# A LoRA merge inside an attention layer: other places and PSUM banks for its 33 tiles, its factors in one step

## The chip, the cores and the metric

One NeuronCore of a Trainium2 chip runs the whole program. The metric is the device time of one execution in microseconds.

## The reference

A macaron stack of two layers on 2048 tokens of width 512: feed-forward, attention, feed-forward, twice. The attention of the first layer is a convolution over three taps, 16 heads of 64 in blocks of 128 tokens, and two projections. The feed-forward of the second layer carries LoRA factors of rank 16 on its three weights:

```python
def _matmul_lora(x, w, a, b, scale=1.0):
    out = jnp.einsum('bsd,hd->bsh', x, w)
    out = out + jnp.einsum('bsr,hr->bsh', jnp.einsum('bsd,rd->bsr', x, a), b) * scale
    return out
...
gate = _matmul_lora(x, gate_w, gate_a, gate_b)
up = _matmul_lora(x, up_w, up_a, up_b)
hidden = jax.nn.silu(gate) * up
out = _matmul_lora(hidden, down_w, down_a, down_b)
```

The kernel does not run the factors beside the weights: it adds their product to the weights once, w + b a, and stores the merged weights in HBM for the two later passes. This merge is what the change touches.

## The kernel before, in words

The program runs five phases: a pass of the first feed-forward, the first attention ("a0"), two passes of feed-forward, the second attention, and a last pass. The merge lives inside a0, where the memory of the feed-forward's hidden tiles is free.

**The merge.** Three weights in 11 tiles each make 33 tiles, in the order gate, up, down of tile 0, of tile 1, and so on (`MERGE_TILES`). A tile's way: SyncE loads it raw into one of six slots (`merge_traffic`, L1705); TensorE forms the product of the factors in a PSUM bank (`MergeTensor.product`, L1743: four matmuls at L1757 for gate and up, one at L1754 for down, with a contraction of 48 rows, at rows 0 of the array for gate and down, at 64 for up); VectorE adds it to the slot (`merge_vector`, L1791, addition at L1797); SyncE stores the slot. The load of tile u + 3 is issued behind the store of tile u. A product waits until the merge of the tile before is done when it goes to the same bank as that, and else until the merge of the tile two before is (L1748 to L1751).

**The factors.** Each is split on the chip into a high part and a rest, in 12 pieces: ScalarE makes a high part (L1776), VectorE the stacked piece (L1786). Products of tiles 0 to 5 need up to 8 pieces, later ones up to 12 (`parts_needed`, L1661).

**The attention around it.** a0 runs over eight sequences, each of four units of heads (c = 0 to 3). A step (i, c) works on several sequences at once, ahead and behind, and every engine has the same loop with its own share (`attn0_loop`, L554; `step` at L838 for TensorE, L937 for ScalarE, L1042 for VectorE). TensorE's share of a step, in order: query/key projections of unit c + 3 (first half), the turning of the probabilities of unit c by transposes, **place 0** of merges, the second half of the projections, a part of the output projection (c = 2), scores of unit c + 2, tokens of sequence i + 2 (c = 2, 3) or a convolution of sequence i + 1 (c = 0), **place 1**, the weighting of unit c - 1, values, a second convolution (c = 0, 1) or projection (c = 2), the join of unit c - 2, **place 2**. VectorE has its merges at places that answer to these; its own order in a step is turned copies, place 0, sums and reciprocals, mask, token rests, maxima, place 1, output rests, place 2. In the steps with i = -1 most of this does not exist yet; the merge begins there.

**Tables.** `MERGES` (L651) says how many tiles each step has at its places 0, 1 and 2. `FACTORS_AT` (L664) says which factor pieces are made where: place 0 of ScalarE and VectorE stands behind the first convolution of a step, place 1 behind the second.

**Banks.** Scores have banks 0 and 1, turned probabilities 2 and 3, the weighting 4, projections and values 5, the join 6 (it accumulates over four steps), and 7 is shared by tokens, convolution and the output projection. `merge_bank` (L672) gives the tiles up to and with step (0, 0) banks 4 and 6 in turn, those of step (0, 1) bank 6, and the later 14 bank 7. At place 2 a product in bank 7 waits until the bank's last user has been read (L683 to L689: token rests, a residual or convolution rests on VectorE). Tokens, convolution, weighting, join and output projection call `merge.settle` (L1737), which waits until every product issued so far has been merged.

Of the kernel before, what the change touches and what calls it, by code (L numbers as in the profile page):

```python
# [15 lines left out]
QT = SEQ // P  # L16
# [446 lines left out]
C_UNITS = PAIRS // UPAIRS  # L463
# [106 lines left out]
def exists(i):  # L570

    return not isinstance(i, int) or 0 <= i < NSEQ
# [69 lines left out]
def attn0_first_tokens_tensor(pe, s, M, C, ps):  # L642

    for t in range(QT):
        pe.wait_ge(s.xn, t + 1)
        for k in range(KD):
# [1 line left out]
        last.then_inc(s.t_done, 1)  # L648


MERGES = {(-1, 0): (0, 0, 2), (-1, 1): (2, 0, 2), (-1, 2): (1, 0, 2), (-1, 3): (1, 0, 2), (0, 0): (1, 1, 2),  # L651
          (0, 1): (1, 0, 2), (0, 2): (0, 0, 1), (0, 3): (1, 0, 1), (1, 0): (1, 0, 1), (1, 1): (1, 0, 1),
          (1, 2): (0, 0, 1), (1, 3): (1, 0, 1), (2, 0): (1, 0, 1), (2, 1): (1, 0, 1)}


def merges_at(i, c, place):

    if not isinstance(i, int) or (i, c) not in MERGES:
        return range(0)
    first = sum(sum(n) for at, n in MERGES.items() if at < (i, c)) + sum(MERGES[i, c][:place])  # L660
    return range(first, first + MERGES[i, c][place])


FACTORS_AT = {(-1, 0, 0): range(0, 6), (-1, 0, 1): range(6, 8), (-1, 1, 1): range(8, 12)}  # L664


def factors_at(i, c, place):

    return FACTORS_AT.get((i, c, place), range(0)) if isinstance(i, int) else range(0)


def merge_bank(u):  # L672

    two = sum(sum(n) for at, n in MERGES.items() if at <= (0, 0))
    one = sum(sum(n) for at, n in MERGES.items() if at <= (0, 1))
    return (4 if u % 2 else 6) if u < two else 6 if u < one else 7


def attn0_tensor(pe, s, M, C, ps, merge, transposes, gate_up):

    def merges(i, c, place):
        for u in merges_at(i, c, place):
            if merge_bank(u) == 7 and place == 2:  # L683
                if c == 2:
                    pe.wait_ge(*((s.res, QT * i) if i else (s.xT_lo, QT * 2 + 1)))
                elif c == 3:
                    pe.wait_ge(s.xT_lo, QT * (i + 3))
                else:
                    pe.wait_ge(s.conv_lo, 3 * (i + 1) + c + 2)  # L689
            merge.product(u, merge_bank(u))  # L690

    def product(out, pairs):

        n = len(pairs)
        for j, (left, right) in enumerate(pairs):
            for q, (a, b) in enumerate(PASSES):
                last = pe.matmul(out, left(a), right(b), start=(j == 0 and q == 0), stop=(j == n - 1 and q == 2))  # L697
        return last

    def cols(at, n):  # L700
        u, c = divmod(at, D)
        return lambda part: M.w[u][part][:, c:c + n]

    def after_tokens(i, t):
        pe.wait_ge(s.xT_lo, QT * i + t + 1)

    def after_conv(i, n):
        pe.wait_ge(s.conv_lo, 3 * i + n + 1)
# [4 lines left out]
    def after_project(i, t):  # L713
        pe.wait_ge(s.res, QT * i + t + 1)

    def tokens(i, t):
        pe.wait_ge(s.xn, QT * i + t + 1)
        if isinstance(i, int):
            merge.settle()
        if t == 0 and exists(i - 3):  # L720
            after_project(i - 3, 0)
        elif t == 0 and exists(i - 1):
            after_conv(i - 1, 2)
        elif t and exists(i - 3):
            after_project(i - 3, 1)
        elif t:
            after_tokens(i, 0)
        for k in range(KD):
            last = pe.transpose(ps[:, 7, k * P:(k + 1) * P], M.xn[:, t, k * P:(k + 1) * P], C.ident[:, :])
        last.then_inc(s.t_done, 1)  # L730

    def convolve(i, n):
        if isinstance(i, int):
            merge.settle()
        if n == 0:
            after_tokens(i, 1)
        else:
            after_conv(i, n - 1)
        product(ps[:, 7, 0:SEQ],
                [(cols(CONV_AT + (tap * KD + k) * 3 * W0 + n * W0, W0),  # L740
                  lambda part, tap=tap, k=k: M.xT[part][:, k, tap:tap + SEQ])
                 for tap in range(TAPS) for k in range(KD)]).then_inc(s.conv_done, 1)
# [77 lines left out]
            last.then_inc(s.wo_done, 1)  # L820

    def project(i, t):
        if isinstance(i, int):
            merge.settle()
        if t and exists(i + 3):
            after_tokens(i + 3, 0)
        elif t:
            after_project(i, 0)
        else:
            pe.wait_ge(s.att_lo, i + 1)  # L830
            if exists(i + 2):
                after_conv(i + 2, 2)
            else:
                after_project(i - 1, 1)
        product(ps[:, 7, :], [(lambda part: M.att[part][:, t * P:(t + 1) * P], cols(PROJ_AT, D))])\
            .then_inc(s.out_done, 1)

    def step(i, c):  # L838
# [3 lines left out]
        if exists(i):  # L842
            turn(i, c)
        merges(i, c, 0)
        if exists(n):
            queries_keys(n, UPAIRS * u + 1)
        if c == 2 and exists(i - 1):
            project(i - 1, 0)
# [3 lines left out]
        if c == 2 and exists(i + 2) and not first_tokens(i + 2):  # L852
            tokens(i + 2, 0)
        if c == 3 and exists(i + 2) and not first_tokens(i + 2):
            tokens(i + 2, 1)
        if c == 0 and exists(i + 1):
            convolve(i + 1, 0)
        merges(i, c, 1)
        n, u = unit_of(i, c - 1)
        if exists(n):  # L860
# [4 lines left out]
        if c < 2 and exists(i + 1):  # L865
            convolve(i + 1, c + 1)
        if c == 2 and exists(i - 1):
            project(i - 1, 1)
        n, u = unit_of(i, c - 2)
        if exists(n):  # L870
            join(n, u)
        merges(i, c, 2)
        if isinstance(i, int) and (i, c) == (NSEQ - 1, 2):
            pe.wait_ge(s.s_read, C_UNITS * NSEQ)
# [102 lines left out]
def attn0_vector(dve, s, M, C, X, ps, factor, merge, statistics, normalised, token_rests_of, hidden):  # L977
# [64 lines left out]
    def step(i, c):  # L1042
# [7 lines left out]
        for m in merges_at(i, c, 0):  # L1050
            merge(m, merge_bank(m))
# [1001 lines left out]
```

## Time and profile before

| | us |
|---|---|
| median of 3 runs (lowest to highest) | 2322.44 (2320.49 to 2323.71) |
| the profiled execution | 2323.77 |
| its span, first to last instruction | 2322.0 |
| first and last merge on VectorE | 412.7 and 571.4 |

The span is what the trace covers; the profiled execution's own time is 1.8 us longer, for what lies around it. All times in rows count from the span's start. Engines in rows: PE is TensorE's matmuls (PEld its weight loads), DVE VectorE, ACT ScalarE, POOL GpSimd, SP SyncE. PEclk is the granted TensorE clock as a share of 2.4 GHz. A name such as L1757 is the line of the kernel.

### The profile page before, as it was taken

What the parts mean: (1) busy time and instruction counts of PE and PEld (TensorE: products, weight loads), DVE (VectorE), ACT (ScalarE), POOL (GpSimd) and SP (SyncE); (2) the same over time, 40 slices, a digit from 0 to 9 for tenths busy, and PEclk for the clock granted to TensorE, in tenths of its full rate; (3) what the DMA queues carried; (4) which work ended last, traced back from release to release, by engine and by line L of the source; (5) the groups of instructions that cost most, each with busy time, mean ns of one, the idle gap of its engine ahead of it and who ended that gap; (6) DMA issues with size and microseconds to landing.
All of it is one profiled execution on the core that took longest, in us unless ns stands there. A gap on an engine that the chain in (4) does not pass through costs nothing.

```text
span 2322.0 us, 35837 instructions
## 1 busy us (share of the span) xinstructions
PE 2233.3 (96%) x13843; PEld 1854.5 (80%) x13843; DVE 1024.4 (44%) x2542; ACT 721.1 (31%) x1560; POOL 767.7 (33%) x670
## 2 busy tenths in 40 slices
PE   6999999899999899999999999989999998999999
PEld 5888887787888688888888888878777786888887
DVE  2333243566656623323332232368777775232221
ACT  1112111344545312211111111146666663112111
POOL 5500042233444770001720001447666667600000
PEclk9999999899999999999999999999999999999999
DMA  5200012322000130000310000200000002200000
GB/s 157 79 0 0 0 48 80 119 95 62 1 0 1 51 97 1 1 0 23 95 34 1 0 0 14 59 1 2 2 3 2 2 2 62 77 19 19 0 18 19
DMA packets 40085, 72.22 MB, mean 31 GB/s; under 512 B 5360, under 2 KB 7152, under 8 KB 39952
## 3 DMA queue, kind: packets, MB, share of 16 engines
q1 hardware_dynamic: 38368, 67.24, 9.9%
q10 hardware_dynamic: 1584, 3.15, 0.4%
q8 instruction: 91, 1.49, 0.3%
q14 instruction: 42, 0.34, 0.0%
HBM read 57.72 MB, written 12.65 MB: 30 GB/s over the span
## 4 chain that ended last, share of the span: by engine, by line
PE 85%; DVE 7%; issue 3%; ACT 2%; POOL 2%; DMA 0%; SPq 0%; DVEq 0%; POOLq 0%; ACTq 0%
PE ps L227 41%; PE ps L244 20%; PE ps L697 7%; PE ps L1308 4%; PE ps L1346 3%; PE ps L1331 2%; PE ps L1317 2%; PE ps L1362 2%; PE ps L212 1%; DVE sb_a_p L1566 1%; PE ps L1379 1%; PE ps L775 1%; DVE sb_a_sums L1018 1%; POOL sb_a_p L623 1%; PE ps L803 1%
## 5 line engine op out<-in xcount | busy, mean ns | idle before, releaser
L227 PE MATMUL ps<-sb_ffn_xT_hi,sb_ffn_gate_hi 128*128 128x512 f32 (+1 forms) x704 | 275.7, 392 | 2.8 <-DVE sb_ffn_xT_lo L348 2.8
L244 PE MATMUL ps<-sb_ffn_down_hi,sb_ffn_hT_hi 128*128 128x512 f32 (+1 forms) x704 | 276.4, 393 | 0.0
L227 PE MATMUL ps<-sb_ffn_xT_hi,sb_ffn_gate_lo 128*128 128x512 f32 (+1 forms) x704 | 275.3, 391 | 0.0
L227 PE MATMUL ps<-sb_ffn_xT_lo,sb_ffn_gate_hi 128*128 128x512 f32 (+1 forms) x704 | 275.1, 391 | 0.0
L227 PE MATMUL ps<-sb_ffn_xT_lo,sb_ffn_up_hi 128*128 128x512 f32 (+1 forms) x704 | 274.4, 390 | 0.0
L227 PE MATMUL ps<-sb_ffn_xT_hi,sb_ffn_up_hi 128*128 128x512 f32 (+1 forms) x704 | 274.2, 390 | 0.0
L227 PE MATMUL ps<-sb_ffn_xT_hi,sb_ffn_up_lo 128*128 128x512 f32 (+1 forms) x704 | 274.2, 390 | 0.0
L244 PE MATMUL ps<-sb_ffn_down_hi,sb_ffn_hT_lo 128*128 128x512 f32 (+1 forms) x704 | 274.2, 389 | 0.0
L244 PE MATMUL ps<-sb_ffn_down_lo,sb_ffn_hT_hi 128*128 128x512 f32 (+1 forms) x704 | 274.1, 389 | 0.0
L302 ACT ACTIVATE sb_ffn_hT_hi<-sb_ffn_act 128x512 fp32r<-128x512 f32 (+1 forms) x176 | 111.2, 632 | 523.8 <-DVE sb_ffn_act L361 523.8
L361 DVE SCALAR_TENSOR_TENSOR sb_ffn_act<-ps,sb_ffn_act 128x512 f32<-128x512 f32 (+1 forms) x88 | 60.8, 691 | 431.1 <-PE ps L227 431.1
L361 DVE SCALAR_TENSOR_TENSOR sb_ffn_act<-ps,sb_ffn_au,sb_ffn_act 128x512 f32<-128x512 f32 (+1 forms) x88 | 66.0, 750 | 389.5 <-PE ps L227 388.0
L162 POOL TENSOR_SCALAR sb_ffn_var_eps<-sb_ffn_mv 128x4 f32<-128x4 f32 x16 | 3.2, 199 | 696.5 <-DVE sb_ffn_mv L329 696.1
L364 DVE TENSOR_TENSOR sb_ffn_hT_lo<-sb_ffn_act,sb_ffn_hT_hi 128x512 fp32r<-128x512 f32 (+1 forms) x176 | 137.3, 780 | 122.8 <-ACT sb_ffn_hT_hi L302 122.8
L1258 POOL TENSOR_TENSOR sb_a_p<-sb_a_p,sb_a_recip 128x512 f32<-128x512 f32 (+1 forms) x128 | 185.4, 1470 | 2.6 <-DVE sb_a_recip L1581 2.6
L227 PEld LDWEIGHTS ps<-sb_ffn_xT_hi,sb_ffn_gate_hi 128*128 128x128 f32 (+1 forms) x704 | 131.0, 186 | 33.1 <-DVE sb_ffn_xT_lo L348 3.4
L227 PEld LDWEIGHTS ps<-sb_ffn_xT_hi,sb_ffn_gate_lo 128*128 128x128 f32 (+1 forms) x704 | 131.0, 186 | 30.0
L227 PEld LDWEIGHTS ps<-sb_ffn_xT_lo,sb_ffn_gate_hi 128*128 128x128 f32 (+1 forms) x704 | 131.1, 186 | 29.2
L244 PEld LDWEIGHTS ps<-sb_ffn_down_hi,sb_ffn_hT_lo 128*128 128x128 f32 (+1 forms) x704 | 132.2, 188 | 27.7
L227 PEld LDWEIGHTS ps<-sb_ffn_xT_hi,sb_ffn_up_hi 128*128 128x128 f32 (+1 forms) x704 | 130.6, 186 | 29.4
L227 PEld LDWEIGHTS ps<-sb_ffn_xT_lo,sb_ffn_up_hi 128*128 128x128 f32 (+1 forms) x704 | 130.6, 186 | 29.5
L227 PEld LDWEIGHTS ps<-sb_ffn_xT_hi,sb_ffn_up_lo 128*128 128x128 f32 (+1 forms) x704 | 130.6, 186 | 29.4
(178 smaller groups left out, 4533.2 us busy)
## 6 DMA issues: line engine op xcount, KB each, us to landing
sb_ffn_stage<-in_L_gate SPq DMA_DIRECT2D x20, 256.0 KB, 2.7
sb_ffn_stage<-in_L_up SPq DMA_DIRECT2D x20, 256.0 KB, 2.7
sb_ffn_stage<-in_L_down SPq DMA_DIRECT2D x20, 256.0 KB, 2.6
sb_ffn_stage<-merged_gate SPq DMA_DIRECT2D x20, 256.0 KB, 2.7
sb_ffn_stage<-merged_up SPq DMA_DIRECT2D x20, 256.0 KB, 2.7
sb_ffn_stage<-merged_down SPq DMA_DIRECT2D x20, 256.0 KB, 2.6
sb_a_stage<-in_a_w SPq DMA_DIRECT2D x18, 256.0 KB, 2.7
out<-sb_x SPq DMA_DIRECT2D x4, 1024.0 KB, 4.2
```

What stands on the lines that cost most here:

```text
L227: last = pe.matmul(ps[0:width(m), 2 * (m % 2) + i, :], w[a][:, c:c + width(m)], M.xT[b][:, k, :], start=(k == 0 and q == 0), stop=(k == KD ...
L244: last = pe.matmul(ps[:, 4 + t, :], M.hT[a][0:width(m), m % HR, t * P:(t + 1) * P], M.down[b][0:width(m), m, :], start=(m == 0 and q == 0) ...
L302: act.activation(M.hT[0][0:r, m % HR, :], M.act[0:r, m % 2, :], ACT.Copy).then_inc(s.h_hi, 1)
L361: dve.scalar_tensor_tensor(out=a, in0=ps[0:r, 2 * (m % 2) + 1, :], scalar=scale, in1=a, op0=ALU.mult, op1=ALU.mult).then_inc(s.h, 1)
L364: dve.tensor_tensor(M.hT[1][0:r, m % HR, :], a, f32(M.hT[0][0:r, m % HR, :]), ALU.subtract).then_inc(s.h_lo, 1)
L697: last = pe.matmul(out, left(a), right(b), start=(j == 0 and q == 0), stop=(j == n - 1 and q == 2))
L1258: pool.tensor_tensor(rows_of(n, u), rows_of(n, u), per_head(M.recip, u, n), ALU.mult).then_inc(s.p, 1)
L1308: last = pe.matmul(ps[:, 7, n * SEQ:(n + 1) * SEQ], M.w[w][k][a][:, t * P:(t + 1) * P], M.xT[b][:, k, :], start=(k == 0 and q == 0), stop= ...
L1317: last = pe.matmul(ps[:, 7, t * SEQ:(t + 1) * SEQ], M.xT[a][:, k, t * P:(t + 1) * P], M.w["wv"][k][b][:, h * SEQ:(h + 1) * SEQ], start=(k ...
L1331: last = pe.matmul(ps[:, j, qt * P:(2 * qt + 1) * P], M.q[rows, t % 2, e, qt * P:(qt + 1) * P], M.k[rows, t % 2, 0:(qt + 1) * P], start=Tr ...
L1346: last = pe.transpose(ps[:, 4 + (3 * u + n) % 2, j * P:(j + 1) * P], M.p[:, u % PBUFS, j, n * P:(n + 1) * P], C.ident[:, :])
L1362: last = pe.matmul(ps[2 * HD1 * j:2 * HD1 * (j + 1), 6, kt * P:SEQ], M.vx[:, kt, UH * t + j, 2 * HD1 * e:2 * HD1 * (e + 1)], pT[:, u % 2, ...
```

## The change

The table of places changes: step (-1, 1) has six tiles in place of four, (0, 0) six in place of four, and from step (0, 2) on every step has one tile in place 0, with a second in place 2 only at c = 0 and 1 (not in (2, 1)); before, it was in place 2 in all of them. The number of tiles stays 33 and the last step stays (2, 1). All twelve factor pieces are made in step (-1, 0), eight behind the first convolution and four behind the second. Tiles 0 to 20 alternate between banks 4 and 6, tile 21 takes bank 6, and tiles 22 to 32 take bank 4, the weighting's, in place of bank 7. Their products wait for output rests of the last unit that used bank 4 (`o_lo`). Tokens, convolution and output projection no longer settle; weighting and join do.

```diff
--- before.py
+++ after.py
@@ -648,9 +648,9 @@
         last.then_inc(s.t_done, 1)
 
 
-MERGES = {(-1, 0): (0, 0, 2), (-1, 1): (2, 0, 2), (-1, 2): (1, 0, 2), (-1, 3): (1, 0, 2), (0, 0): (1, 1, 2),
-          (0, 1): (1, 0, 2), (0, 2): (0, 0, 1), (0, 3): (1, 0, 1), (1, 0): (1, 0, 1), (1, 1): (1, 0, 1),
-          (1, 2): (0, 0, 1), (1, 3): (1, 0, 1), (2, 0): (1, 0, 1), (2, 1): (1, 0, 1)}
+MERGES = {(-1, 0): (0, 0, 2), (-1, 1): (2, 2, 2), (-1, 2): (0, 0, 2), (-1, 3): (1, 0, 2), (0, 0): (2, 2, 2),
+          (0, 1): (2, 0, 1), (0, 2): (1, 0, 0), (0, 3): (1, 0, 0), (1, 0): (1, 0, 1), (1, 1): (1, 0, 1),
+          (1, 2): (1, 0, 0), (1, 3): (1, 0, 0), (2, 0): (1, 0, 1), (2, 1): (1, 0, 0)}
 
 
 def merges_at(i, c, place):
@@ -661,7 +661,7 @@
     return range(first, first + MERGES[i, c][place])
 
 
-FACTORS_AT = {(-1, 0, 0): range(0, 6), (-1, 0, 1): range(6, 8), (-1, 1, 1): range(8, 12)}
+FACTORS_AT = {(-1, 0, 0): range(0, 8), (-1, 0, 1): range(8, 12)}
 
 
 def factors_at(i, c, place):
@@ -671,22 +671,16 @@
 
 def merge_bank(u):
 
-    two = sum(sum(n) for at, n in MERGES.items() if at <= (0, 0))
-    one = sum(sum(n) for at, n in MERGES.items() if at <= (0, 1))
-    return (4 if u % 2 else 6) if u < two else 6 if u < one else 7
+    early = sum(sum(n) for at, n in MERGES.items() if at <= (0, 1))
+    return (4 if u % 2 else 6) if u < early - 1 else 6 if u < early else 4
 
 
 def attn0_tensor(pe, s, M, C, ps, merge, transposes, gate_up):
 
     def merges(i, c, place):
         for u in merges_at(i, c, place):
-            if merge_bank(u) == 7 and place == 2:
-                if c == 2:
-                    pe.wait_ge(*((s.res, QT * i) if i else (s.xT_lo, QT * 2 + 1)))
-                elif c == 3:
-                    pe.wait_ge(s.xT_lo, QT * (i + 3))
-                else:
-                    pe.wait_ge(s.conv_lo, 3 * (i + 1) + c + 2)
+            if (i, c) > (0, 1):
+                pe.wait_ge(s.o_lo, C_UNITS * i + c - int(place == 0))
             merge.product(u, merge_bank(u))
 
     def product(out, pairs):
@@ -715,8 +709,6 @@
 
     def tokens(i, t):
         pe.wait_ge(s.xn, QT * i + t + 1)
-        if isinstance(i, int):
-            merge.settle()
         if t == 0 and exists(i - 3):
             after_project(i - 3, 0)
         elif t == 0 and exists(i - 1):
@@ -730,8 +722,6 @@
         last.then_inc(s.t_done, 1)
 
     def convolve(i, n):
-        if isinstance(i, int):
-            merge.settle()
         if n == 0:
             after_tokens(i, 1)
         else:
@@ -820,8 +810,6 @@
             last.then_inc(s.wo_done, 1)
 
     def project(i, t):
-        if isinstance(i, int):
-            merge.settle()
         if t and exists(i + 3):
             after_tokens(i + 3, 0)
         elif t:
```

## Rows read from the trace of the kernel before

**Rows 1.** The page, part 4: shares of the chain that ended last.

```profile
PE 85%; DVE 7%; issue 3%; ACT 2%; POOL 2%; DMA 0%; SPq 0%; DVEq 0%; POOLq 0%; ACTq 0%
```

**Rows 2.** Windows by stage: us, busy (instructions), then clock, DMA share, GB/s.

```profile
411.83:432.65 20.82, 17.70 (x103) 15.62 (x103) 10.59 (x19) 6.61 (x16) 0.00 (x0) 0.75 0.41 139
432.65:461.70 29.05, 24.49 (x169) 21.46 (x169) 14.97 (x21) 9.76 (x17) 11.98 (x7) 0.88 0.38 127
461.70:484.43 22.73, 20.62 (x170) 18.25 (x170) 14.15 (x21) 10.19 (x20) 5.69 (x3) 0.92 0.36 117
484.43:533.39 48.96, 45.45 (x386) 39.32 (x385) 31.99 (x48) 21.20 (x42) 19.47 (x11) 1.00 0.25 76
533.39:580.68 47.29, 44.78 (x386) 39.16 (x385) 29.49 (x44) 21.20 (x42) 16.29 (x11) 1.00 0.21 65
580.68:623.64 42.96, 41.31 (x369) 36.56 (x367) 26.40 (x39) 21.44 (x42) 17.68 (x11) 1.00 0.01 2
```

**Rows 3.** Windows of the four stretches at a low clock, same columns.

```profile
413.65:420.50 6.85, 6.75 (x30) 6.33 (x30) 1.67 (x3) 0.86 (x3) 0.00 (x0) 0.51 0.56 195
427.30:430.70 3.40, 3.40 (x24) 2.95 (x24) 1.39 (x4) 0.84 (x2) 0.00 (x0) 0.52 1.01 311
444.40:451.20 6.80, 6.80 (x37) 6.23 (x38) 4.10 (x7) 1.78 (x3) 2.19 (x2) 0.51 0.70 231
475.10:478.50 3.40, 3.40 (x19) 3.38 (x17) 1.99 (x4) 1.44 (x3) 0.00 (x0) 0.52 0.86 269
```

**Rows 4.** Groups of instructions by line, 410 to 572: merges, down products (busy, mean ns).

```profile
L1797 DVE TENSOR_TENSOR sb_merge_slot<-ps,sb_merge_slot 128x512 f32<-128x512 f32 (+2 forms) x33 | 21.9, 677 | 4.2 <-PE ps L1757 2.6 <-PE ps L1754 1.3
...
L1754 PE MATMUL ps<-sb_merge_narrow,sb_merge_wide 48*128 48x512 f32 (+1 forms) x11 | 5.4, 487 | 2.6 <-DVE sb_merge_slot L1797 1.0 <-DVE sb_x L1040 0.8 <-DVE sb_a_cv_lo L980 0.8
```

**Rows 5.** Waits of PE, 410 to 572: us in total, times, longest.

```profile
PE ps L1757 <- DVE sb_merge_slot L1797: 5.0, 5, 2.2
PE ps L1757 <- DVE sb_a_xT_lo L992: 2.3, 3, 0.8
PE ps L788 <- POOL sb_a_p L623: 1.5, 1, 1.5
PE ps L697 <- ACT sb_a_v L917: 1.3, 1, 1.3
PE ps L1754 <- DVE sb_merge_slot L1797: 1.0, 3, 0.7
...
PE ps L697 <- DVE sb_merge_slot L1797: 0.2, 1, 0.2
```

**Rows 6.** Timeline of PE: products, and the first matmul of a join.

```profile
410.67 0.67 PE L1757 MATMUL ps<-sb_merge_wide,sb_merge_narrow 48*128 48x128 f32 x8
...
426.49 0.63 PE L1757 MATMUL ps<-sb_merge_wide,sb_merge_narrow 48*128 48x128 f32 x4 [2.23 <-DVE sb_merge_slot L1797]
...
474.06 0.63 PE L1757 MATMUL ps<-sb_merge_wide,sb_merge_narrow 48*128 48x128 f32 x4 [1.35 <-DVE sb_merge_slot L1797]
...
579.97 0.28 PE L816 MATMUL ps<-sb_a_oT_hi,sb_a_w_hi 128*128 128x256 f32 x1
```

**Rows 7.** Timeline of VectorE: factor pieces, sums, output rests.

```profile
411.69 1.05 DVE L1786 SCALAR_TENSOR_TENSOR sb_merge_wide<-sb_merge_hi,sb_minus_hi,sb_merge_raw_wide 128x344 fp32r<-128x344 f32 x2
...
423.72 2.02 DVE L1786 SCALAR_TENSOR_TENSOR sb_merge_wide<-sb_merge_hi,sb_minus_hi,sb_merge_raw_wide 128x344 fp32r<-128x344 f32 x4
...
480.63 1.22 DVE L1018 TENSOR_REDUCE sb_a_sums<-sb_a_p 128x8 f32<-128x1024 f32 x1 [2.41 <-ACT sb_a_p L922]
...
484.83 0.87 DVE L980 SCALAR_TENSOR_TENSOR sb_a_oT_lo<-ps,sb_a_bias,sb_a_oT_hi 128x256 fp32r<-128x256 f32 x2
```

**Rows 8.** Timeline of ACT: one query copy.

```profile
424.70 0.46 ACT L899 ACTIVATE sb_a_q<-ps,sb_a_bias 128x256 f32<-128x256 f32 x1
```

**Rows 9.** DMA issues, 444 to 448: KB each, us to landing.

```profile
sb_merge_slot<-in_L_up SPq DMA_DIRECT2D x1, 256.0 KB, 3.1
...
sb_merge_slot<-in_L_gate SPq DMA_DIRECT2D x1, 256.0 KB, 5.9
```

## The prediction, as it was put on record

> **What bounds the kernel now.** I read the chain that ended last first: TensorE holds 85% of it and VectorE 7% [rows 1], so a change pays where TensorE idles or runs slowly. Then I cut the stretch in which the 33 merge tiles are made, 411.83 to 580.68, at starts of query/key projections, and set beside it the next four steps, the first with no tile [rows 2]. Those take 42.96 us; the same four steps with seven tiles take 48.96, with six 47.29: 6.0 and 4.3 us more, or 0.86 and 0.72 a tile, where a product itself holds TensorE 0.63 us (gate or up [rows 6]) or 0.49 (down [rows 4]). A part of what tiles cost is waiting. The three stages ahead hold 18 tiles at a mean granted clock of 0.75, 0.88 and 0.92 [rows 2].
>
> The windows split that clock up: four stretches lie at 0.51 to 0.52, the lower level of 1.2 GHz, 20.45 us in sum, in which TensorE is busy 20.35 [rows 3]; what lies between is at 2.4 GHz. Busy time at half the clock costs half of itself, some 10 us for the four. Ahead of the second stands a product's wait of 2.23 us for a merge, ahead of the fourth one of 1.35 [rows 6], ahead of the third waits of 1.3 for values and 1.5 for probabilities [rows 5]. The same list tells what products wait for: merges on VectorE (5.0 + 1.0 us) and token rests of the next sequence (2.3, three times) [rows 5]; smaller sums are residuals and convolution rests. Those last kinds exist because late products share bank 7 with tokens, convolution and projection.
>
> **The change part by part.** I follow TensorE's queue through the five stages with the durations of the rows; a gain is how much shorter a stage becomes.
>
> Settle calls. The three removed ones (tokens, convolution, projection) cost 0.2 us in this trace: one convolution waited for a merge [rows 5]; elsewhere the merge was done. Their removal alone gives that 0.2 and costs nothing, since the weighting and the join, which share the banks, still settle.
>
> Stage 1, 411.83 to 432.65 (steps (-1, 1) and (-1, 2)). Four factor pieces (VectorE 423.72, 2.02 us) move behind convolution 1, where two stand now (411.69, 1.05 us) [rows 7]. The first merge there comes 1.0 us later, and with it the product that waits for it: -1.0. ScalarE's part is as short and ends as its next copy is due: nothing. In the old place those four were what the 2.23 us wait was for: +2.2. The second slow stretch stood behind that wait; I take it to vanish, half of 3.40 [rows 3]: +1.7. Products 4 and 5 now run ahead of convolution 2, at the lower clock; that convolution, now nearly all at the lower clock (6.2 us against 4.5 at the higher), starts 2.2 us later and so runs about two thirds at the higher: +1.1. One tile more by the end of the stage, and a pair at the lower clock: -1.0. With no product between two query/key projections, the second waits for ScalarE's two copies of 0.46 us [rows 8]: -0.9, and -0.1 at the values. Sum +1.9 to a rounding.
>
> Stage 2, to 461.70 (steps (-1, 3) and (0, 0)): nine tiles for seven. A gate and an up product issued together take 0.67 us for eight matmuls [rows 6], hardly more than four, as they read different rows; up and down do the same. So two more tiles cost -0.9. Shorter waits +0.6 (values come 0.4 nearer, a merge 0.2), the settle +0.2. The third slow stretch keeps its waits of 1.3 and 1.5 us in front; I leave its length, but more of it falls on waiting: +0.9. Sum +0.8.
>
> Stage 3, to 484.43 (steps (0, 1) and (0, 2)): four tiles as before. The 1.35 us wait goes, as no two products of one bank follow at a step's end: +1.35; the slow stretch behind it: +1.7, half of 3.40 [rows 3]. The product at the end of (0, 2) leaves with its 0.8 us wait [rows 5], pairing gives 0.3. Against that, tile 20's raw data is asked for behind the store of tile 17, 4 us ahead, and loads of a burst land 3.1 to 5.9 us after issue [rows 9]: the weighting settles that tile, -0.5; 0.2 goes at the values' copy. Sum +3.4.
>
> Stages 4 and 5. From join to the next projection is 0.71 us without a product (579.97 [rows 6] to 580.68 [rows 2]); the seven such ends here take 2.22, 1.68, 1.84, 2.12 in stage 4 and 2.22, 1.82, 1.65 in stage 5. With a product but no bank-7 wait such an end is 0.71 + 0.6 = 1.3, without one 0.7. Gains: 1.5, 0.35, 0.55, 1.4 and 1.5, 0.5, 0.95. The new wait for VectorE's output rests costs nothing at a step's end: the rests are of this step's weighting, and a convolution lies between. In mid-step, with tokens, it costs: rests end 5.07 us after VectorE begins its sums (480.63 to 485.70 [rows 7]), one queue without a gap, and TensorE, no longer held at the step's end, would be there 0.6 us ahead of them. Behind the waiting product stand the second projection, ScalarE's copies and exponential, and so the next sums. I take 0.7, 0.8 (stage 4) and 1.0 us (stage 5) in three such steps, 0.55 for a product put into step (1, 2), which had none in the middle, and 0.15 a step back for swapped down and gate tiles. Sums +1.9 and +2.3.
>
> In all 1.9 + 0.8 + 3.4 + 1.9 + 2.3 = 10.3 us. Behind 580.68 only the start moves. SyncE's stores and loads keep their order and come earlier; GpSimd's instructions are untouched. The profiled execution took 2323.77 us, which makes 2313.5; it lies 1.33 above the median of the runs, 2322.44, so against that the forecast is 2312.1.
>
> Bounds of what no row shows. The clock under the new order: 1.7 us lost for each short slow stretch that stays or comes, as much won for each of the two long ones that halves. The mid-step wait: nothing each, where TensorE comes as late as now, to 2.0, VectorE's maxima and rests (483.70 to 485.70 less one maximum's overlap); I take the lower middle, from the one place where both queues could be laid side by side.
>
> One rule weighs against this. The rows show drops behind waits of products on merges. The Trainium skill, page "TensorE: Matmul & The Clock Gate", section "A second HAM failure mode: psum-queue depth-cycling", says that cycling through PSUM banks can leave TensorE idle for moments between groups of matmuls so often that its clock swings between its levels. By that rule products in bursts over banks 4 and 6 bring more drops, and the sum turns into a loss (third rival); the trace agrees in two places of four, and through stages 4 and 5, with a wait at nearly every product, it does not.
>
> **The rivals.** First, the drops stay: the wait near 425 is replaced by that for the copies, the 1.35 us one by that for tile 20. For: 0.75 to 0.92 in these stages [rows 2]. Against: both new waits are shorter. Two of 1.7 us, or three, come off: gain 5.2 to 6.9, about 2316.
>
> Second, output rests bind: each of six mid-step products from tile 23 on waits for them, the projection behind it delays the exponential and so the next rests. At 1 us more each than I took the gain is 4.3: about 2318. For: sums to rests is one queue. Against: with no tiles that loop fits into 42.96 us [rows 2].
>
> Third, slower: the clock stays low from 413.65 to 484.43, where the bursts are. Beyond the 20.45 us of rows 3 that is 50 more, in which TensorE is busy some 85%, at half cost 21 us: 10.3 - 21 makes about 2333. It decides once busy time at the lower clock grows by 30 us. Against: after each drop here the clock came back within 6.85 us, under products of the same kinds.
>
> Fourth, the waits only move: a product freed from bank 7 meets the next wait for a merge, and nothing comes of it. Against: most steps have one tile in each place, with a whole step's VectorE work between.
>
> **How the numbers follow.** A measurement here can tell 0.2% from no change, 4.6 us: faster means under 2317.8. Forecast, gains 6.9 to 13.6 (two short drops less, or both long ones halved too): 0.60, its own range 2308.8 to 2315.5. First rival 0.20, of which 0.03 ends within 0.2%; second 0.12, of which 0.09; third 0.05; fourth 0.03, all of it. Faster 0.60 + 0.17 + 0.03 = 0.80, same 0.15, slower 0.05. The range runs from 2308.5 to 2318.5: it takes in the first rival and most of the second.
>
> **What would show it.** Right: no wait of 2 us near 425, slow stretches in two places only, 33 merges [rows 4] with the last about 10 us earlier, stages 4 and 5 near 47 and 45 us, mid-step products waiting some 0.6 us for output rests, and 42.96 for the four steps behind. Wrong: slow stretches at new places, a weighting that waits over 1 us for a raw tile, a first group without tiles that is longer than now.

## The result and the profile after

| | us |
|---|---|
| kernel before, median of 11 runs on the same chip (lowest to highest) | 2320.44 (2316.64 to 2323.71) |
| changed kernel, median of 11 runs | 2312.42 (2307.43 to 2317.11) |
| ratio, 95% interval | 0.9963 [0.9951, 0.9975] |
| the changed kernel's profiled execution, its span | 2307.43, 2305.6 |

The medians lie 8.0 us apart. The two profiled executions lie 16.3 us apart, twice as much: the one of before is above all 11 of its runs, the one of the changed kernel is the shortest of its 11. So a second execution of each was profiled on one other chip (below). The windows of the five stages and of the next four steps, the changed kernel's first profile, columns as in [rows 2]:

```profile
408.58:426.43 17.85, 15.12 (x107) 13.15 (x107) 10.33 (x18) 5.97 (x14) 0.00 (x0) 0.90 0.58 192
426.43:452.37 25.94, 21.84 (x175) 19.10 (x174) 16.11 (x23) 9.76 (x17) 11.99 (x7) 1.00 0.53 183
452.37:472.43 20.06, 18.79 (x169) 16.61 (x170) 13.21 (x20) 10.06 (x20) 4.69 (x3) 1.00 0.49 158
472.43:519.58 47.15, 45.13 (x386) 39.23 (x386) 31.41 (x48) 21.21 (x42) 19.05 (x12) 1.00 0.20 65
519.58:564.38 44.80, 43.35 (x378) 37.95 (x377) 28.23 (x43) 21.19 (x42) 17.68 (x11) 1.00 0.11 36
564.38:607.33 42.95, 41.33 (x369) 36.57 (x367) 26.43 (x39) 21.38 (x42) 17.68 (x11) 1.00 0.01 2
```

The stages are 2.97, 3.11, 2.67, 1.81 and 2.49 us shorter than in [rows 2], 13.05 in sum; 3.25 more lie ahead of 408.58, where the change moves only two factor pieces: 0.90 of them because TensorE's first matmul came earlier (at 17.03 us, before at 17.93), the rest because less of that part ran at the low clock. The four steps behind have their old length. The same windows of the first three stages, and their three stretches at a low clock, in the second profile of the changed kernel:

```profile
409.28:428.64 19.36, 16.64 (x106) 14.67 (x106) 10.33 (x18) 5.97 (x14) 0.00 (x0) 0.82 0.54 177
428.64:458.17 29.53, 26.35 (x174) 23.03 (x173) 16.18 (x23) 9.75 (x17) 11.99 (x7) 0.83 0.48 160
458.17:477.65 19.48, 18.80 (x170) 16.61 (x170) 13.31 (x20) 10.06 (x20) 4.69 (x3) 1.00 0.49 163
...
414.00:420.80 6.80, 6.80 (x33) 6.68 (x33) 1.29 (x2) 0.84 (x2) 0.00 (x0) 0.50 0.84 272
431.00:434.30 3.30, 3.30 (x23) 3.08 (x22) 0.69 (x1) 1.65 (x3) 0.75 (x1) 0.51 0.94 287
441.20:448.40 7.20, 7.20 (x39) 6.25 (x39) 4.65 (x8) 1.78 (x3) 2.11 (x2) 0.53 0.85 287
```

The program is the same, and stage 2 takes 29.53 us in place of 25.94. The first profile has one such stretch in all five stages:

```profile
413.30:416.70 3.40, 3.40 (x18) 3.28 (x18) 1.29 (x2) 0.84 (x2) 0.00 (x0) 0.53 0.88 281
```

What PE waited for in the first profile, 407 to 566 (us in total, times, longest), beside [rows 5]:

```profile
PE ps L1742 <- DVE sb_merge_slot L1785: 1.7, 1, 1.7
PE ps L691 <- DVE sb_a_xT_lo L980: 1.5, 2, 0.8
PE ps L778 <- POOL sb_a_p L623: 1.5, 1, 1.5
PE ps L793 <- DVE sb_merge_slot L1785: 1.3, 1, 1.3
PE ps L1745 <- DVE sb_merge_slot L1785: 1.2, 2, 0.8
PE ps L1745 <- DVE sb_a_oT_lo L968: 1.1, 2, 0.5
PE ps L691 <- ACT sb_a_v L905: 1.1, 1, 1.1
PE ps L691 <- ACT sb_a_k L887: 0.9, 1, 0.9
...
PE ps L1742 <- DVE sb_a_oT_lo L968: 0.5, 1, 0.5
```

Products (now L1742 for down, L1745 for gate and up) wait for merges for 2.9 us, where it was 6.0. Their waits for token rests at the ends of steps are gone. New are three waits of 0.54 us for output rests (`sb_a_oT_lo`), and one of 1.3 us at the weighting (L793) for a merge. That merge was late for a transfer: on VectorE the additions wait for raw tiles twice, which they did not in [rows 4].

```profile
DVE sb_merge_slot L1785 <- DMA sb_merge_slot<-in_L_down: 3.6, 2, 2.0
```

### The profile page after: what moved, and what is told of

The parts are those of the page before. It is cut to its first block, busy times and chain, and to the rows that moved or that the text cites. A ratio compares the mean times of both kernels' runs of the same rounds, so it can differ in the third digit from the quotient of the medians.

```text
span 2305.6 us, 35832 instructions
## 1 busy us (share of the span) xinstructions
PE 2222.3 (96%) x13843; PEld 1843.9 (80%) x13843; DVE 1020.6 (44%) x2542; ACT 721.1 (31%) x1560; POOL 767.8 (33%) x670
## 4 chain that ended last, share of the span: by engine, by line
PE 86%; DVE 7%; issue 3%; ACT 2%; POOL 2%; DMA 0%; SPq 0%; DVEq 0%; POOLq 0%; ACTq 0%
PE ps L227 42%; PE ps L244 21%; PE ps L691 7%; PE ps L1296 4%; PE ps L1334 3%; PE ps L1319 2%; PE ps L1305 2%; PE ps L1350 2%; PE ps L212 1%; PE ps L1367 1%; DVE sb_a_p L1554 1%; DVE sb_a_sums L1006 1%; POOL sb_a_p L623 1%; PE ps L765 1%; DVE sb_a_p L993 1%
## 5 line engine op out<-in xcount | busy, mean ns | idle before, releaser
L244 PEld LDWEIGHTS ps<-sb_ffn_down_hi,sb_ffn_hT_hi 128*128 128x128 f32 (+1 forms) x704 | 132.2, 188 | 27.1
```

Source lines behind the costliest of these rows:

```text
L244: last = pe.matmul(ps[:, 4 + t, :], M.hT[a][0:width(m), m % HR, t * P:(t + 1) * P], M.down[b][0:width(m), m, :], start=(m == 0 and q == 0) ...
```

## The experiments

Twelve kernels ran. In the table: the stages' lengths in one profiled execution each, how much of the first three was at 1.2 GHz (twice the share that the granted clock lacks, quarter by quarter of a microsecond), the median of the timed runs and the ratio to the kernel before on the same chip. Where a granted clock is turned into time below, the time is the share that the clock lacks times the span. That is an estimate and an upper bound, as TensorE also waits at the low clock: in stage 2 of the changed kernel's second profile it gives 5.1 us for 10.2 at the low clock, and the two profiles differ there by 3.6.

| kernel | stages 1, 2, 3 | 4, 5 | low clock, us | median, us | ratio, 95% |
|---|---|---|---|---|---|
| before | 20.82, 29.05, 22.73 | 48.96, 47.29 | 20.4 | 2320.44 | |
| before, second profile | 20.73, 29.07, 22.72 | 48.91, 47.28 | 20.4 | 2319.51 | |
| changed | 17.85, 25.94, 20.06 | 47.15, 44.80 | 3.4 | 2312.42 | 0.9963 [0.9951, 0.9975] |
| changed, second profile | 19.36, 29.53, 19.48 | 47.16, 44.80 | 17.0 | 2315.43 | 0.9979 [0.9968, 0.9990] |
| e1, factors alone | 18.01, 26.04, 22.70 | 48.93, 47.25 | 10.2 | 2317.94 | 0.9996 [0.9987, 1.0006] |
| e2, bank alone | 19.27, 27.53, 23.82 | 51.42, 51.07 | 14.7 | 2326.37 | 1.0026 [1.0014, 1.0038] |
| e3, new places, bank 7 | 20.19, 30.04, 20.55 | 46.78, 44.65 | 17.0 | 2316.24 | 0.9988 [0.9978, 0.9997] |
| e4, changed, old factors | 18.67, 28.33, 20.40 | 47.16, 44.77 | 13.6 | 2313.25 | 0.9968 [0.9958, 0.9978] |
| e7, changed, with settles | 21.17, 29.72, 19.44 | 47.13, 44.80 | 17.0 | 2316.94 | 0.9986 [0.9976, 0.9995] |
| e8, changed, filled | 17.88, 25.97, 19.27 | 47.15, 44.83 | 3.4 | 2308.88 | 0.9949 [0.9933, 0.9966] |
| e9, banks mixed, loads early | 19.32, 29.54, 18.75 | 45.91, 44.20 | 17.0 | 2311.64 | 0.9964 [0.9951, 0.9978] |
| e10, e9 filled | 16.33, 25.94, 18.73 | 45.96, 44.18 | 0 | 2305.26 | 0.9936 [0.9922, 0.9949] |
| e11, changed, loads early | 20.28, 29.52, 18.75 | 47.14, 44.84 | 20.4 | 2314.10 | 0.9972 [0.9960, 0.9984] |
| e12, before, filled | 16.60, 26.05, 21.43 | 48.94, 47.28 | 0 | 2320.62 | 1.0001 [0.9992, 1.0011] |

### The parts, one at a time

The kernel before with the new factor places alone:

```diff
-FACTORS_AT = {(-1, 0, 0): range(0, 6), (-1, 0, 1): range(6, 8), (-1, 1, 1): range(8, 12)}
+FACTORS_AT = {(-1, 0, 0): range(0, 8), (-1, 0, 1): range(8, 12)}
```

> The kernel before with the new places of the factor pieces alone. My theory: the first product behind convolution 1 waits 1.0 us more, the wait of 2.2 us near 425 falls below 1 us, stages 2 to 5 keep their lengths at the high clock (48.96 and 47.29 us for the last two); 1 to 3 us off the whole, the larger end if the slow stretch behind that wait goes too. Rival A (the gain is a matter of the clock alone): the whole follows the number of slow stretches, 1.7 us each. Rival B (factor pieces only move the wait): stage 1 as long as before, no gain.

The first stage lost its 2.23 us wait [rows 6] and the stretch at a low clock behind it (18.01 us for 20.82); stage 2 was at the full clock too. Stages 3 to 5 stood still. Stage 2 kept its waits (1.29 us for values, 1.52 for probabilities, 0.43 for a merge), and here no drop followed them. On the whole 1.5 us less than before, which the interval doesn't tell from nothing. The profiled execution is the shortest of the ten, and their mean granted clock, 0.9927, is hardly above the 0.9923 of the kernel before on that chip: what the clock gained in this profile isn't in the mean.

The kernel before with bank 4 for the late tiles and without the three settle calls:

```diff
-    return (4 if u % 2 else 6) if u < two else 6 if u < one else 7
+    return (4 if u % 2 else 6) if u < two else 6 if u < one else 4
...
+            if (i, c) > (0, 1):
+                pe.wait_ge(s.o_lo, C_UNITS * i + c - int(place == 0))
...
-        if isinstance(i, int):
-            merge.settle()
...
```

> The kernel before with bank 4 in place of 7 for the late tiles (tile 19 on) and without the three settle calls; places and factors stay as before. My theory: at the end of steps with c = 2 or 3 there is no convolution between the weighting and the product, so TensorE waits there for output rests, some 2.6 us in place of 0.8 for bank 7; stages 4 and 5 grow by 1 to 2 us each, the whole is 2 to 5 us slower than before. Rival C (the bank is what pays): the waits on bank 7 go and stages 4 and 5 shrink towards 47.2 and 44.8 us.

Slower, by 7 us. The first rows of PE's waits, 409 to 582, and the windows of stages 4 and 5:

```profile
PE ps L1746 <- DVE sb_a_oT_lo L969: 6.4, 3, 2.7
PE ps L1746 <- DVE sb_merge_slot L1786: 4.0, 3, 2.2
```

```profile
479.92:531.34 51.42, 49.26 (x386) 42.62 (x385) 30.59 (x45) 21.39 (x42) 17.06 (x11) 0.91 0.23 73
531.34:582.41 51.07, 47.57 (x386) 41.59 (x385) 29.60 (x45) 21.17 (x42) 16.85 (x11) 0.93 0.19 60
```

With the old table products stand at the end of steps with c = 2 and 3, where no second convolution lies between the weighting and them, so they wait for that weighting's rests: 2.67 us at the end of stage 3 and again in stage 5, 1.09 and 0.24 in stage 4. And the clock, which stays at 1.00 in these stages in every other kernel of the table, is 0.91 and 0.93. That can be the larger part of the loss: over the ten runs the mean granted clock is 0.9905, for the kernel before 0.9923, which makes up to 4.2 of the 7 us. Less what the clock costs there (0.09 of 51.42 us, up to 4.6) stage 4 would be near 47 us, not longer than the 48.96 of before, so by this estimate the bank's own waits cost only in stages 3 and 5. With the old table the bank loses; the new one keeps such tiles out of the ends of c = 2 and 3.

The changed kernel with bank 7 for the late tiles, its waits and settle calls:

```diff
-    return (4 if u % 2 else 6) if u < early - 1 else 6 if u < early else 4
+    return (4 if u % 2 else 6) if u < early - 1 else 6 if u < early else 7
...
```

> The changed kernel with bank 7 kept for the late tiles, with settle calls and waits for the last reader of bank 7. My theory: the places pay, not the bank. The three waits of 0.54 us for output rests in mid-step go, 0.4 us come at each of three step ends with a product; stage 4 near 47 us, stage 5 near 45, the whole within 1.5 us of the changed kernel. Rival C (the bank pays): stages 4 and 5 go back towards 48.96 and 47.29, the whole 3 to 5 us slower than the changed kernel.

The three waits of 0.54 us are gone, three of 0.38 stand at ends of steps, and stages 4 and 5 were even 0.4 and 0.15 us shorter than with bank 4. So the new places make the gain there, with either bank.

The changed kernel with the factors at their old places (the first diff, reversed):

> The changed kernel with the factor pieces made where they were before. My theory: products 6 and 7 need a piece that now comes behind convolution 2 (2.0 us on VectorE), so a wait of 2 to 3 us comes back near 422, and with it a slow stretch may; stage 1 is 1 to 3.5 us longer than the changed kernel's 17.85 us, stages 4 and 5 keep 47.15 and 44.80. Rival B: the factors' place is worth nothing, stage 1 stays within 0.5 us of 17.85 but for the clock.

The wait of 2 to 3 us near 422 did not come. Products 6 and 7, and the longest wait of the stage:

```profile
421.90 0.67 PE L1745 MATMUL ps<-sb_merge_wide,sb_merge_narrow 48*128 48x128 f32 x8
...
424.77 0.39 PE L691 MATMUL ps<-sb_a_cv_hi,sb_a_w_hi 128*128 128x256 f32 x1 [1.29 <-ACT sb_a_k L887]
```

Products 6 and 7 need seven pieces: `parts_needed` gives at most 6 for tiles 0 to 5 and at most 8 for tiles 6 to 14, and eight are made in step (-1, 0) with the old factor places too. The 2.23 us wait [rows 6] was for merges that stood behind four pieces in VectorE's queue, and the new table has no product left in place 0 of step (-1, 2) to wait for them. The first product of the stage waits 0.68 us where the changed kernel has 1.66; the wait for the key copy is 1.29 for 0.93. Stage 1, 18.67 us with 6.8 at the low clock, lies between the changed kernel's two profiles (17.85 with 3.4, 19.36 with 6.8), and the median between its two medians. So beside the new table the factors' new place shows no gain of its own.

The changed kernel with the three settle calls back:

```diff
+        if isinstance(i, int):
+            merge.settle()
...
```

> The changed kernel with the three settle calls put back. In the order before they cost 0.2 us. Theory: in the new order two tiles stand right ahead of convolution 2 and 4, so a convolution waits for two merges; stage 1 grows by some 1.3 us and a wait of over 1 us at a convolution shows; stages 4 and 5 stay. Rival (my prediction's view): nothing, within 0.3 us at the high clock.

PE's first row of waits, 411 to 575, is a convolution that waits for a merge, for 1.45 us at 419.94 and 0.79 at 456.85:

```profile
PE ps L691 <- DVE sb_merge_slot L1791: 2.2, 2, 1.5
```

In the old order those calls cost 0.2 [rows 5]; behind the new bursts in place 1 they cost 2.2. On the whole 1.5 us above the changed kernel on the same chip (2316.94 and 2315.43), at nearly the same mean granted clock (0.9919 and 0.9916); the two ratios' intervals overlap.

### The same two kernels again

> The kernel before once more, for a second trace. Theory (the order of instructions brings the slow stretches on): stages 4 and 5 repeat at 48.96 and 47.29 us within 0.1; slow stretches stand again behind the waits near 425, 440 and 473, in sum 14 to 20 us in stages 1 to 3. Rival (they come by chance of each execution): they stand elsewhere or differ in sum by more than 7 us, and stages 1 to 3 with them.

> The changed kernel once more, with a second trace. Theory: stages 4 and 5 repeat at 47.15 and 44.80 us; slow stretches in stages 1 to 3 sum to 3 to 8 us. Rival (chance): 10 us or more of them, stages 1 to 3 at 67 us or more in place of 63.85, a whole near 2314.

In its two profiles the kernel before has the same stages to 0.1 us and the same four stretches. That doesn't show that it always has them: both executions, 2323.77 and 2323.16 us, are among its longest, and its 19 timed runs on this chip go from 2316.99 to 2323.71 at granted clocks of 0.991 to 0.994. The changed kernel's two profiles differ, as the rival had it. The start of its second stage on PE, first profile, then second:

```profile
428.21 0.63 PE L1745 MATMUL ps<-sb_merge_wide,sb_merge_narrow 48*128 48x128 f32 x4 [0.81 <-DVE sb_merge_slot L1785]
428.77 0.39 PE L691 MATMUL ps<-sb_a_cv_hi,sb_a_w_hi 128*128 128x256 f32 x1
429.00 0.28 PE L691 MATMUL ps<-sb_a_cv_lo,sb_a_w_hi 128*128 128x256 f32 x1
...
438.04 0.63 PE L1745 MATMUL ps<-sb_merge_wide,sb_merge_narrow 48*128 48x128 f32 x4 [0.43 <-DVE sb_merge_slot L1785]
```

```profile
430.43 0.63 PE L1745 MATMUL ps<-sb_merge_wide,sb_merge_narrow 48*128 48x128 f32 x4 [0.81 <-DVE sb_merge_slot L1785]
430.99 0.54 PE L691 MATMUL ps<-sb_a_cv_hi,sb_a_w_hi 128*128 128x256 f32 x1
431.32 0.42 PE L691 MATMUL ps<-sb_a_cv_lo,sb_a_w_hi 128*128 128x256 f32 x1
...
440.89 0.69 PE L1745 MATMUL ps<-sb_merge_wide,sb_merge_narrow 48*128 48x128 f32 x4 [0.44 <-DVE sb_merge_slot L1785]
```

The same product waits 0.81 us for the same merge. In one execution the next matmul takes 0.28 us, in the other 0.42: the clock fell there, and again behind the 0.44 us wait. Each of these drops has a wait ahead of it, but the same wait stands in the first profile without one: it doesn't decide alone. The kernel before has one like it without a drop, too (0.84 us at 434.46). What decides stays open. Stages 4 and 5 agree to 0.01 us in the two profiles. Over whole executions the change did not bring less low clock: the mean granted clock of its ten timed runs on this chip is 0.9916, that of the kernel before 0.9926.

### Do the waits bring the clock down?

Matmuls without use were put where PE waits, into bank 2 while it is free, so that the clock's part could be told from the waits' own. First in the changed kernel (43 matmuls added, nothing left out):

```diff
+            if u in (2, 10):
+                fill(12 if u == 2 else 6)
...
+    def fill(n):
+        for _ in range(n):
+            pe.matmul(ps[:, 2, 0:SEQ], M.w[0][0][:, 0:P], M.w[0][0][:, 0:SEQ], start=True, stop=True)
...
+        if isinstance(i, int) and i == 0 and r in (3, 6):
+            fill(7)
...
+        if isinstance(i, int) and (i, c) == (0, 0):
+            fill(11)
```

> The changed kernel with filling matmuls (weights by weights, 0.7 to 1.5 us, into bank 2) where TensorE waits in steps (-1, 1) to (0, 0): at product 2, projection 3, product 10, projection 6 and the first turning. They add work and shorten nothing. Theory (clock): no slow stretch between 405 and 470, the mean clock of the runs at 0.994 or above, the whole 1 to 4 us below the changed kernel. Rival: the waits are not what brings the clock down; same clock, and the whole equal or up to 1 us longer.

Added work made it shorter: 2308.88 (2307.41 to 2311.26, 4 runs) against 2315.43 (2307.82 to 2318.34, 10 runs) on the same chip. The two ratios' intervals don't overlap. The mean granted clock of the runs rose from 0.9916 to 0.9958, worth up to 9.6 us, so the added matmuls themselves cost some 3 at most. One stretch stayed, against the expectation: from 417.3 to 420.7, with no wait over 0.22 us in the five us ahead of it. And no run has the same matmuls at places where TensorE doesn't wait, so that it is the filled waits that hold the clock up, and not the shift of all that follows, is argued and not shown.

In the kernel before, with 57 such matmuls ahead of its four stretches (and a wait for the turned copies ahead of one place, so that bank 2 is free):

> The kernel before plus matmuls without use where it waits ahead of its four slow stretches. If the waits bring the clock down, the slow stretches fall from 20.4 us to 10 or less, stages 1 to 3 shorten by 4 to 8 us in sum (from 72.5), stages 4 and 5 stay at 48.9 and 47.3, and the time is 2312 to 2316. Rival: the clock does not depend on these waits, or matmuls of this kind do not count for it: 20 us of slow stretches, stages longer by the matmuls, 2320 to 2324.

The windows of its first three stages, and of two stretches of the second attention with what stands ahead of each:

```profile
410.96:427.56 16.60, 16.09 (x125) 14.15 (x125) 10.55 (x19) 6.62 (x16) 0.00 (x0) 1.00 0.47 157
427.56:453.61 26.05, 24.65 (x194) 21.72 (x194) 14.98 (x21) 9.76 (x17) 11.98 (x7) 1.00 0.46 154
453.61:475.04 21.43, 20.61 (x180) 17.98 (x180) 14.15 (x21) 10.07 (x20) 5.70 (x3) 1.00 0.36 123
1695.00:1699.60 4.60, 1.56 (x13) 1.15 (x12) 1.36 (x3) 2.47 (x8) 2.22 (x2) 0.99 0.02 7
1699.60:1706.30 6.70, 6.69 (x39) 4.61 (x40) 4.35 (x22) 2.34 (x7) 2.58 (x3) 0.50 0.01 2
1804.00:1806.70 2.70, 1.62 (x16) 1.26 (x16) 1.53 (x3) 1.98 (x8) 0.36 (x1) 0.75 0.03 9
1806.70:1812.30 5.60, 5.60 (x37) 3.72 (x38) 4.17 (x22) 2.17 (x6) 1.65 (x2) 0.51 0.01 3
```

In the stages the theory held: no stretch at a low clock, 8.5 us less, stages 4 and 5 as before. On the whole it failed: no gain. In this execution 7.6 us came back behind stage 5. There 20.4 us are at the low clock, where the kernel before has 10.2; 10.2 more at half the clock make 5.1. Another 2.4 are waits in the second attention that the profile puts down to nothing it shows (5.9 us in place of 3.5). Whether the other nine runs lost it in the same place can't be seen; all ten lie at 2318.54 or more, at clocks of 0.993 to 0.995 against 0.991 to 0.994. In the mean the clock did rise, from 0.9925 to 0.9942; that is worth up to 4 us, and as nothing came off the whole, the added matmuls and waits cost about as much. So the clock rose by less than half of what it did in e8, and that part stays open. Low clock behind stage 5 is not this kernel's alone: the profile of e10 (below), the longest of that kernel's five runs, has 20.4 us there as well, the other profiles 6.8 to 13.7.

### A version that takes the findings up

Bank 4 for the late tiles at the end of a step, bank 7 for those in place 0 (each then goes to the bank that is free the longest), settles back only where they don't hold the bursts, raw loads issued one tile earlier:

```diff
+    if u >= early:
+        return 4 if any(u in merges_at(i, c, 2) for i, c in MERGES) else 7
...
+        if isinstance(i, int) and i >= 2:
+            merge.settle()
...
-        done = u - MERGE_SLOTS // 2
+        done = u - 2
```

> The changed kernel with each late tile in the bank whose last user is oldest: bank 4 at the end of a step, bank 7 in place 0 and 1, the settle calls back only where such a product can come before them, and raw loads issued one tile earlier. If the waits are what the table of places left over, the three mid-step waits of 0.54 us for output rests and the wait of 0.7 to 1.3 us at the weighting are gone: stage 4 46.5 to 46.8, stage 5 about 44.6, and at the same granted clock 2 to 3 us less than the changed kernel, 2309 to 2311. Rival: those waits only move to the merge or to the token rests (stage 4 stays within 0.3 of 47.15) and the clock decides the rest: within 1 us of the changed kernel at the same clock.

The same with 43 added matmuls, as in e8:

> The kernel of the run before plus some 50 matmuls without use in five places of stages 1 and 2 where TensorE waits. If the waits bring the clock down, slow stretches in the three first stages fall to 3.4 us or none, the mean granted clock is 0.995 or more, and the time is 2305 to 2308. Rival: the clock follows something else (slow stretches stay at 7 to 17 us as in two of three traces of kernels with the new places): no shorter than the run before.

The changed kernel with only the last two lines of that diff:

> The changed kernel with the raw load of each tile issued one tile earlier (behind the store of the tile four ahead). If the wait at the weighting near 457 us is for tile 20's raw data, it goes (0.7 to 1.3 us), and VectorE's waits for data near 441 and 457 us with it; stages 4 and 5 stay at 47.15 and 44.80; 0.5 to 1.5 us less than the changed kernel at the same clock. Rival: the store of the slot's tile holds the load back, so that the load lands no earlier and the wait stays.

In e11 the wait at the weighting and both of VectorE's for raw tiles are gone, and stage 3 takes 18.75 us (20.06 and 19.48 in the changed kernel): the wait was for the transfer, and SyncE could issue it earlier. The gain doesn't show in the median; this execution had 20.4 us at the low clock. In e9 the mid-step waits are gone as well: 45.91 and 44.20 us, 1.84 less than the changed kernel in sum; stage 4 went below the 46.5 that was expected at best. By the median it is again within what the clock moves; at the same granted clock it would be some 2 us under the changed kernel on the second chip (2311.64 at 0.9922, 2315.43 at 0.9916), as expected. e10's windows, stages 1 to 5:

```profile
411.06:427.39 16.33, 15.88 (x126) 13.96 (x126) 10.34 (x18) 5.97 (x14) 0.00 (x0) 1.00 0.70 226
427.39:453.33 25.94, 24.92 (x198) 22.05 (x197) 16.10 (x23) 9.75 (x17) 11.98 (x7) 1.00 0.55 183
453.33:472.06 18.73, 18.73 (x169) 16.58 (x169) 13.22 (x20) 10.07 (x20) 4.69 (x3) 1.00 0.51 169
472.06:518.02 45.96, 45.24 (x386) 39.29 (x385) 31.24 (x48) 21.21 (x42) 19.06 (x12) 1.00 0.22 66
518.02:562.20 44.18, 43.26 (x378) 37.94 (x377) 28.12 (x43) 21.21 (x42) 17.67 (x11) 1.00 0.10 32
```

No stretch at a low clock in the five stages, and in stage 3 PE is busy from end to end. It took 2305.26 us (2304.33 to 2308.24), every run below every run of e9 (2308.59 to 2314.11); its interval, 0.9922 to 0.9949, lies below that of the changed kernel's first comparison. It is the shortest here.

## Why the prediction was right, and where it wasn't

**The time.** 2312.42 us measured, 2312.1 forecast. The sum behind it was less exact: 10.3 us off a median of three runs, 2322.44; eleven runs put the kernel before at 2320.44, so the gain measured is 8.0, and 4.1 on the second chip. A base that was 2 us high made up for most of a gain forecast too large: that the two figures agree to 0.3 us is luck. What the change won in both pairs of profiles lies in stages 3 to 5: 6.97 and 7.47 us, 7.6 forecast. Stages 1 and 2 gave 6.08 in the first pair and 0.91 in the second, 2.7 forecast, and over the timed runs on the second chip the clock took back up to 2.4 us (0.9916 for 0.9926).

**Stages 4 and 5: right.** Forecast 1.9 and 2.3, measured 1.81 and 2.49, 1.75 and 2.48 in the second pair. The mid-step waits for output rests are 0.54 us each where 0.6 was worked out and 0.7, 0.8 and 1.0 were taken with what follows; three of seven mid-step products from tile 23 on have one (the second rival counts six such products). The four steps behind are 42.95. e3 shows the cause: the places.

**Stage 3: right in kind.** Forecast 3.4, measured 2.67 and 3.24. The 1.35 us wait and the stretch behind it are gone in every kernel with the new table. The wait for tile 20's raw data, taken at 0.5, was 1.3 and 0.7; it was mis-sized, and e11 shows that it is what I named. Over 1 us was named as a sign of being wrong. The last merge came 24.8 us earlier (571.4, now 546.6), not some 10: it also moved from the end of step (2, 1) to its middle.

**Stages 1 and 2: the step that failed** is the one that gave each slow stretch a fate: two vanish, two stay. The one behind the factors did go (e1), but the +2.2 and +1.7 are not the factors' alone: with the new table that wait is gone with the old factor places too (e4). And the changed kernel has no fixed set of them: its stages 1 and 2 gained 2.97 and 3.11 us in one execution, 1.37 and -0.46 in the other, where 1.9 and 0.8 were forecast. The clock decides the difference, by 6.8 and 10.2 us of low clock in the second and 3.4 and none in the first. At the same low clock little is left: with 6.8 us of it stage 1 takes 18.01 us in e1 and 19.36 in the changed kernel, which has one tile more there; with none, stage 2 takes 26.04 and 25.94, with two more. The prediction had read from one profile which waits are followed by a drop, as if that were a property of the order of work. In the second execution a product's wait of 0.81 us is followed by one that the forecast had not, at a new place, which it had named as a sign of being wrong. The Trainium skill, page "TensorE: Matmul & The Clock Gate", section "What's actually happening", calls the number of slow matmuls at a kernel's start run-variable. The traces agree: of the feed-forward's first matmuls, which the change doesn't touch, 14 take 0.62 us or more in the first profile of the kernel before, 7 and 6 in the two of the changed kernel (later ones take 0.39). In the middle of the program the two profiles of the changed kernel differ too, 3.4 against 17.0 us.

**The settle calls.** "Their removal alone gives that 0.2 and costs nothing" holds for the old order. That the new order would make them cost 2.2 us of waits (e7) was not seen: with two tiles in place 1 of step (-1, 1) the convolution behind them would have to sit out their merges.

**The rivals.** The first (the drops stay, about 2316) has the time of the second chip, 2315.43, and nearly the number of drops in the second profile, but not their places: none follows the wait for the copies (0.93 us at 424.54) or that for tile 20 (0.67 at 463.28). The second didn't come true: rests cost 0.54. The third, a loss by the clock, didn't happen in the changed kernel: with its bursts over banks 4 and 6 the first three stages have 3.4 and 17.0 us at the low clock, before 20.4. e2 shows one of that kind, as bank 4 under the old table brought low clock into stages 4 and 5. The fourth fell with stages 4 and 5.

## What to carry to other kernels

Where the time of a stage hangs on a granted clock that falls behind short waits, take a second profile of the same kernel before giving a stretch at the low clock a fate, and look at the granted clock of all timed runs: what differs between two profiles of one program was the clock's here, but two that agree may both be of the same kind, as those of the kernel before were. A bank is as good as the age of its last use at the place where it is asked for: choose it by place, not for a whole row of tiles. And a gain seen in the windows of one execution still needs the timed runs: e12 had 8.5 us in its windows and none in its median.

## What the runs showed of the hardware

Added matmuls made a kernel shorter, twice: 43 of them in waits took 6.5 us off the changed kernel (2315.43 to 2308.88) and 6.4 off e9 (2311.64 to 2305.26), by a granted clock of 0.996 in place of 0.992. In the kernel before 57 of them cleared the same stages, the clock rose only to 0.994, and the time stayed; in the one execution profiled two other stretches stood some 1250 us later, in a part of the program that was not touched. Waits of one length stood with and without a drop behind them: 0.81 us in two executions of one program, and 1.3, 1.5 and 0.4 us in a row in the kernel before (a drop) and in e1 (none).
